# Two tables of zeros and ones: at which steps the row-maximum matmuls are issued in a cross-attention block

## The chip, the cores and the metric

The kernel runs on one core of a Trainium2 chip. The metric is device time in microseconds for one execution, smaller is better. It has five engines that run their own instruction streams and meet at semaphores: TensorE (PE in the profile, PEld for its weight loads), VectorE (DVE), ScalarE (ACT), GpSimd (POOL) and SyncE (SP), which here issues the DMAs.

## The reference, cut to what matters

A decoder layer in float32 for 4 sequences of 512 tokens with 256 features: self-attention with a dynamic convolution, cross-attention to a context of 1601 tokens, and a mixture of experts, each with a residual and a layer norm behind it. The change lies in the cross-attention:

```python
q = (x @ w_q).reshape(b, n, 16, 64)
kv = (context @ w_kv).reshape(b, m, 2, 16, 64)      # m = 1601
k, v = (kv[:, :, 0], kv[:, :, 1])
attn = jnp.einsum('bnhd,bmhd->bhnm', q, k) * 64 ** -0.5
attn = jax.nn.softmax(attn, axis=-1)                # over the 1601 keys
out = jnp.einsum('bhnm,bmhd->bnhd', attn, v).reshape(b, n, 1024)
return out @ w_out + b_out
```

## The kernel before

**Rounds and blocks.** The cross-attention goes through 16 rounds (4 batches by 4 groups of four heads), after an opening stretch that prepares the first. A round has two *blocks*, one for each pair of heads: `p` is 0 in the first block and 1 in the second. Rounds 1 and 2, then 3 (which ends a batch and prepares the next one's context), then 4, and so on, come out of one loop over batches; round 0 and the last have forms of their own. In a block the 1601 keys are taken in 13 tiles of up to 128, t = 0 to 12.

**Steps.** Each engine walks through the same list of steps and does its part of each, in that order, so the list fixes the order on every engine at once. The list is written by `block()`. Its steps:

- `S t`: scores of key tile t for both heads, eight matmuls of 512 columns into one of two PSUM buffers `ps_s` (L842). ScalarE then takes exp(t) of them into `xa_pexp` (L942). S needs the exp of two tiles before.
- `PV t`: the exponentials times the values (L856), accumulated in `ps_pv`; GpSimd adds the same exponentials to `xa_total` (L1001), for the softmax's sum. PVs come in twos behind odd t.
- `K c`, `Q`: projections of keys (four pieces of 402 columns, c = 0 to 3) and queries for the *next* block (L827). ScalarE copies the high half (L953, L959), VectorE subtracts it for the low half (L1048, L1054). K0, Q and K1 stand at the end of the block before, K2 and K3 behind t = 1.
- `MX`: a matmul of 402 columns for one head, one key piece c and one quarter q of the queries (L887). VectorE takes the maximum of each row of it (L1060). The maxima give the shift of the softmax of the next block. There are 32 for a block, in 16 pairs (one for each head of the pair). I call the pairs M0 to M15: M0 to M3 are key piece 0, M4 to M7 piece 1, and so on.
- `SH`: the maxima of the block, turned into a row (L895), at its end.
- `V t`: projections of the values, second block only, two behind each odd t from 3 on; ScalarE copies them (L977).
- `RS`: the sum over partitions of `xa_total` of the block before (L910), at t = 3 ahead of the PVs. Then, behind S4, S5, S6 and S7: `R1`, four reciprocals of 128 columns on VectorE (L1075), `R2`, the product of the attention's output with them (VectorE, L1080), behind S7 as well, `R3` (ScalarE, L967) and `R4` (VectorE, L1083) behind S8. `OP`: two output projections behind S9 (L827); VectorE adds them to `X` (L1090).
- In a round that ends a batch the first block also splits the next context: `CX 0` behind t = 5 (ScalarE, then GpSimd L1012) and `CX 1` behind t = 8 (ScalarE, then VectorE L1040). `WA` (behind t = 10 of the first block) and `WB` (behind t = 6 of the second) do the same for the weights, on ScalarE and GpSimd.

**The ring.** K, Q, MX, SH, V, RS and OP share three PSUM banks `ps_ring` in turn. TensorE waits for the bank's last reader before it writes there, with the first weight load of the step, and everything behind it on TensorE waits too:

```python
RING = 3
...
def take_bank(n):
    r = n.slot()
    need(pe, drained[r], n.of("ring%d" % r))
    return r
```

**Where the pairs go.** `block()` takes the pairs from their list in order: `MX_BEFORE[t]` of them ahead of `S t` and `MX_BEHIND[t]` directly behind it, ahead of K, RS, PV, V and the R steps of that t:

```python
for t in range(MT):
    some(MX_BEFORE[t])
    steps.append(("S", p, t))
    some(MX_BEHIND[t])
    before, behind = more.get(t, ((), ()))
    steps.extend(before)
    if t % 2 == 1 and t >= 3:
        steps += [("PV", p, t - 3), ("PV", p, t - 2)]
    steps.extend(behind)
```

All blocks but the last round's second take their pairs through these tables. The opening stretch has its own order, with a pair or two ahead of each V step and the last two pairs together at its end.

Of the kernel before, what the change touches and what calls it, by code (L numbers as in the profile page):

```python
# [520 lines left out]
NPB = 7  # L521


MX_BEFORE = (0, 0, 1, 0, 0, 0, 0, 0, 0, 0, 1, 0, 1)
MX_BEHIND = (1, 1, 1, 1, 1, 1, 1, 1, 1, 1, 1, 1, 1)


def pexp_buffer(t):
# [24 lines left out]
def block(p, more, maxima, tail):  # L553
# [4 lines left out]
    def some(k):  # L558
        for _ in range(k):
            if maxima:  # L560
                steps.extend(maxima.pop(0))
# [6 lines that stand above are left out]
# [1098 lines left out]
```

## Time and profile before

| | |
|---|---|
| device time, median of 3 runs | 2013.0 us (2012.76 to 2015.64) |
| the profiled execution | 2013.0 us; span from first to last instruction 2011.3 us |
| mean granted TensorE clock over the span | 0.923 |
| TensorE matmuls busy | 1737.2 us (86%), 10682 |
| TensorE weight loads busy | 1215.7 us (60%), 10682 |
| GpSimd busy | 1329.7 us (66%), 711 |
| VectorE busy | 1188.0 us (59%), 2046 |
| ScalarE busy | 833.1 us (41%), 1228 |

The cross-attention's rounds run from about 278 to 1720 us. Busy time of matmuls counts each until its modelled end, so neighbours overlap and short waits are covered by the end of the one before; the start times are exact. In a timeline, equal instructions that follow each other are one row: its start, the time until the last one's end, and xcount. Brackets at the end of a row give the idle time of the engine before it and what ended it; a row without them had none. Times in one block are best read from the start of its S0.

### The profile page before, as it was taken

Reading aid. Unit: us, or ns where it says so; the run is one execution under the profiler, and the core shown is the slowest. Engines: PE = TensorE matmul, PEld = TensorE weight load, DVE = VectorE, ACT = ScalarE, POOL = GpSimd, SP = SyncE. Lnnn points to the kernel's source line nnn. Section 1 sums busy time; section 2 is a strip of 40 time slices with the busy share of each in tenths; the row PEclk is TensorE's granted clock in tenths of the full one; section 3 lists DMA queues with packets and bytes.
Section 4 is the critical chain, followed back from the end, with each engine's and each line's share of the span. In section 5 each row is a group of like instructions: output and inputs, shape, how many; then the busy total and the mean of one; then the engine's idle time right before and its main releaser. Section 6 shows DMA issues by size and latency. Waiting matters only on the chain. (4 is left out here: it accounts for less than half of the span.)

```text
span 2011.3 us, 32713 instructions
## 1 busy us (share of the span) xinstructions
PE 1737.2 (86%) x10682; PEld 1215.7 (60%) x10682; DVE 1188.0 (59%) x2046; ACT 833.1 (41%) x1228; POOL 1329.7 (66%) x711
## 2 busy tenths in 40 slices
PE   7553599999999999999999999999999998419990
PEld 5442466666656666675666666566666664408980
DVE  5787555556565656556565666655565663643435
ACT  3111234445444544444444544454444443314440
POOL 3988437677676767676675676676776678454544
PEclk8776699999999999999999999999999999559995
DMA  6000200000200000010000001000000000321223
GB/s 189 1 21 21 84 1 22 1 22 0 75 1 22 20 4 22 0 53 22 22 1 23 1 21 53 22 22 1 22 1 22 16 1 1 126 94 61 69 64 128
DMA packets 37813, 68.09 MB, mean 34 GB/s; under 512 B 3560, under 2 KB 27504, under 8 KB 36656
## 3 DMA queue, kind: packets, MB, share of 16 engines
q1 hardware_dynamic: 33936, 56.12, 8.2%
q0 software_dynamic: 3744, 10.23, 1.6%
q8 instruction: 80, 1.31, 0.3%
q14 instruction: 53, 0.43, 0.1%
HBM read 52.84 MB, written 13.50 MB: 33 GB/s over the span
## 5 line engine op out<-in xcount | busy, mean ns | idle before, releaser
L1001 POOL TENSOR_TENSOR xa_total<-xa_total,xa_pexp 128x1024 f32<-128x1024 f32 (+1 forms) x352 | 858.9, 2440 | 63.9 <-ACT xa_pexp L942 38.6
L1060 DVE TENSOR_REDUCE xa_parts<-ps_ring 128x1 f32<-128x402 f32 x1024 | 532.4, 566 | 268.0 <-PE ps_ring L887 254.7
L942 ACT ACTIVATE xa_pexp<-ps_s 128x1024 f32<-128x1024 f32 (+1 forms) x416 | 426.2, 1026 | 401.1 <-PE ps_s L842 364.9
L856 PE MATMUL ps_pv<-xa_pexp,xa_v 128*64 128x512 f32 (+1 forms) x1664 | 399.7, 604 | 0.0
L887 PE MATMUL ps_ring<-xa_k_hi,xa_q_hi 64*128 64x402 f32 x1024 | 244.5, 377 | 7.5 <-DVE xa_parts L1060 5.2
L856 PEld LDWEIGHTS ps_pv<-xa_pexp,xa_v 128*64 128x64 f32 (+1 forms) x1664 | 106.1, 136 | 181.8 <-issue 143.0
L842 PE MATMUL ps_s<-xa_q_hi,xa_k_hi 64*128 64x512 f32 (+1 forms) x832 | 202.2, 437 | 3.3 <-DVE xa_k_lo L1048 1.4
L1048 DVE TENSOR_TENSOR xa_k_lo<-ps_ring,xa_k_hi 128x402 fp32r<-128x402 f32 (+1 forms) x128 | 73.7, 576 | 217.9 <-ACT xa_k_hi L953 217.9
L887 PEld LDWEIGHTS ps_ring<-xa_k_hi,xa_q_hi 64*128 64x128 f32 x1024 | 148.9, 186 | 79.2 <-issue 23.8
L1001 POOL TENSOR_TENSOR xa_total<-xa_pexp 128x1024 f32<-128x1024 f32 x32 | 76.4, 2387 | 163.3 <-ACT xa_pexp L942 161.9
L842 PE MATMUL ps_s<-xa_q_neg,xa_row_one 64*128 64x512 f32 (+1 forms) x832 | 179.9, 393 | 0.0
L842 PE MATMUL ps_s<-xa_q_lo,xa_k_hi 64*128 64x512 f32 (+1 forms) x832 | 179.3, 392 | 0.0
L842 PE MATMUL ps_s<-xa_q_hi,xa_k_lo 64*128 64x512 f32 (+1 forms) x832 | 179.1, 392 | 0.0
L977 ACT COPY xa_v<-ps_ring 128x256 f32<-128x256 f32 (+1 forms) x208 | 77.5, 373 | 186.1 <-PE ps_ring L827 184.2
L1075 DVE RECIPROCAL xa_inv<-xa_sums 128x128 f32<-128x128 f32 x128 | 120.0, 942 | 26.9 <-ACT xa_sums L964 26.9
L1016 POOL TENSOR_TENSOR xa_wa_lo<-wa_raw,xa_wa_hi 128x1536 fp32r<-128x1536 f32 x17 | 59.0, 3473 | 103.8 <-ACT xa_wa_hi L987 103.8
L842 PEld LDWEIGHTS ps_s<-xa_q_hi,xa_k_hi 64*128 64x128 f32 (+1 forms) x832 | 82.1, 182 | 67.0 <-issue 40.0
L827 PEld LDWEIGHTS ps_ring<-xa_wa_hi,xa_ctx_hi 128*128 128x128 f32 (+1 forms) x416 | 62.6, 186 | 64.1 <-issue 60.9
L842 PEld LDWEIGHTS ps_s<-xa_q_neg,xa_row_one 64*128 64x128 f32 (+1 forms) x832 | 91.5, 181 | 14.4
L842 PEld LDWEIGHTS ps_s<-xa_q_lo,xa_k_hi 64*128 64x128 f32 (+1 forms) x832 | 91.2, 181 | 14.2
L1020 POOL TENSOR_TENSOR xa_wb_lo<-wb_raw,xa_wb_hi 128x512 fp32r<-128x512 f32 x16 | 22.0, 1376 | 116.2 <-ACT xa_wb_hi L990 116.2
L953 ACT CAST xa_k_hi<-ps_ring 128x402 fp32r<-128x402 f32 (+1 forms) x128 | 63.3, 495 | 79.5 <-PE ps_ring L827 79.5
(263 smaller groups left out, 3011.7 us busy)
## 6 DMA issues: line engine op xcount, KB each, us to landing
wa_raw<-in_pack_a SPq DMA_DIRECT2D x17, 768.0 KB, 4.4
ex_w_raw<-in_pack_e SPq DMA_DIRECT2D x8, 1026.0 KB, 5.3
ctx_raw<-in_ctxT SPq DMA_DIRECT2D x4, 1601.0 KB, 8.5
wb_raw<-in_pack_b SPq DMA_DIRECT2D x16, 256.0 KB, 2.6
ex_w_hi<-ybuf SPq DMA_DIRECT2D x8, 512.0 KB, 8.4
sa_xT<-in_xT SPq DMA_DIRECT2D x8, 256.0 KB, 6.1
X<-in_x SPq DMA_DIRECT2D x1, 2048.0 KB, 11.6
x_hi<-sa_x1s_hi SPq DMA_DIRECT2D x16, 128.0 KB, 2.1
```

The costliest lines, as they stand in the source:

```text
L827: ins = nc.tensor.matmul(out, w, x, start=q == 0, stop=q == len(terms) - 1)
L842: ins = nc.tensor.matmul(ps_s[0:m, t_of(n), h, :], kk[half(h)], qq[half(h), :], start=q == 0, stop=q == 3)
L856: ins = nc.tensor.matmul(ps_pv[half(h), :], v[0:m, t, at:at + XD], pexp[0:m, buf, h, :], start=t == 0, stop=t == MT - 1)
L887: nc.tensor.matmul(ps_ring[:, r, 0:CW], q_hi[p][half(h), q * P:(q + 1) * P], k_hi[p][half(h), KC0[c]:KC0[c] + CW], start=True, stop=True)\
L942: nc.scalar.activation(pexp[0:m, buf], ps_s[0:m, (p * MT + t) % 2], ACT.Exp, scale=XD ** -0.5)\
L953: nc.scalar.copy(k_hi[p][:, KC0[c] + skip:KC0[c] + CW], ps_ring[:, r, skip:CW])\
L977: nc.scalar.copy(v[0:rows(t), t, :], ps_ring[0:rows(t), r, 0:4 * XD]).then_inc(drained[r], 1)
L1001: nc.gpsimd.tensor_tensor(total[p][0:m], first, pexp[0:m, buf], ALU.add).then_inc(s["add_done"], 1)
L1016: nc.gpsimd.tensor_tensor(wa_lo[:], wa_raw[:], wa_hi[:].bitcast(F32), ALU.subtract)\
L1048: nc.vector.tensor_tensor(k_lo[p][:, cols], ps_ring[:, r, skip:CW], k_hi[p][:, cols].bitcast(F32), ALU.subtract).then_inc(drained[r], 1)
L1060: nc.vector.tensor_reduce(parts[:, h, q, c:c + 1], ps_ring[:, r, 0:CW], AX.X, ALU.max)\
L1075: nc.vector.reciprocal(inv[:, cs], sums[:, cs]).then_inc(s["inv_ready"], 1)
```

## The change

Only the two tables change. The number of pairs in a block stays 16, the pairs' own order stays, and so do all other steps.

```diff
-MX_BEFORE = (0, 0, 1, 0, 0, 0, 0, 0, 0, 0, 1, 0, 1)
-MX_BEHIND = (1, 1, 1, 1, 1, 1, 1, 1, 1, 1, 1, 1, 1)
+MX_BEFORE = (0, 0, 0, 0, 1, 0, 0, 1, 0, 0, 1, 0, 1)
+MX_BEHIND = (0, 1, 1, 1, 1, 1, 1, 1, 1, 1, 1, 1, 1)
```

The order that results, up to where both are the same again (| marks what stands at one t; PV, V and R steps left out):

```
before: S0 M0 | S1 M1 K2 K3 | M2 S2 M3 | S3 M4 RS | S4 M5 | S5 M6 | S6 M7    | S7 M8 | S8 M9
after:  S0    | S1 M0 K2 K3 |    S2 M1 | S3 M2 RS | M3 S4 M4 | S5 M5 | S6 M6 | M7 S7 M8 | S8 M9
```

In the second block two PVs and two Vs stand behind the pair of t = 3, 5 and 7; in the first block two PVs.

## Rows read from the trace of the kernel before

**Rows 1.** Busy time by stage: an ordinary round, then one that ends a batch.

```profile
1183.00:1272.00 89.00, 88.78 (x563) 59.28 (x562) 53.83 (x94) 42.58 (x59) 62.82 (x26) 1.00 0.08 30
541.00:637.00 96.00, 91.01 (x563) 60.98 (x562) 59.00 (x95) 45.42 (x61) 68.18 (x27) 0.96 0.07 23
```

**Rows 2.** Timeline of TensorE, round 6, first block (S0 at 817.87).

```profile
817.87 0.51 PE L842 MATMUL ps_s<-xa_q_hi,xa_k_hi 64*128 64x512 f32 x2
...
820.63 0.64 PE L827 MATMUL ps_ring<-xa_ctx_hi,xa_wb_hi 128*128 128x402 f32 x2
...
823.04 0.62 PE L887 MATMUL ps_ring<-xa_k_hi,xa_q_hi 64*128 64x402 f32 x2
...
824.32 0.91 PE L887 MATMUL ps_ring<-xa_k_hi,xa_q_hi 64*128 64x402 f32 x2
...
826.38 1.08 PE L910 MATMUL ps_ring<-xa_total,ones 128*64 128x512 f32 x4
827.28 1.89 PE L856 MATMUL ps_pv<-xa_pexp,xa_v 128*64 128x512 f32 x8
829.11 0.50 PE L842 MATMUL ps_s<-xa_q_hi,xa_k_hi 64*128 64x512 f32 x2
...
830.14 0.35 PE L887 MATMUL ps_ring<-xa_k_hi,xa_q_hi 64*128 64x402 f32 x2
830.33 0.39 PE L842 MATMUL ps_s<-xa_q_hi,xa_k_hi 64*128 64x512 f32 x2
...
831.25 0.35 PE L887 MATMUL ps_ring<-xa_k_hi,xa_q_hi 64*128 64x402 f32 x2
831.54 1.94 PE L856 MATMUL ps_pv<-xa_pexp,xa_v 128*64 128x512 f32 x8
...
835.83 1.94 PE L856 MATMUL ps_pv<-xa_pexp,xa_v 128*64 128x512 f32 x8
...
840.44 1.94 PE L856 MATMUL ps_pv<-xa_pexp,xa_v 128*64 128x512 f32 x8
```

**Rows 3.** Timeline of VectorE in the same block.

```profile
830.53 1.06 DVE L1060 TENSOR_REDUCE xa_parts<-ps_ring 128x1 f32<-128x402 f32 x2 [3.19 <-PE ps_ring L887]
831.51 0.94 DVE L1075 RECIPROCAL xa_inv<-xa_sums 128x128 f32<-128x128 f32 x1
832.37 0.99 DVE L1060 TENSOR_REDUCE xa_parts<-ps_ring 128x1 f32<-128x402 f32 x2
...
838.70 0.83 DVE L1080 TENSOR_TENSOR xa_att<-xa_pv_sb,xa_inv 128x512 f32<-128x512 f32 x1 [0.19 <-DVE xa_inv L1075]
...
840.58 1.73 DVE L1083 TENSOR_TENSOR xa_att_lo<-xa_att,xa_att_hi 128x512 fp32r<-128x512 f32 x1
```

**Rows 4.** Timeline of GpSimd: in that block, and in the second block.

```profile
831.68 10.07 POOL L1001 TENSOR_TENSOR xa_total<-xa_total,xa_pexp 128x1024 f32<-128x1024 f32 x4 [0.89 <-ACT xa_pexp L942]
...
856.78 7.34 POOL L1001 TENSOR_TENSOR xa_total<-xa_total,xa_pexp 128x1024 f32<-128x1024 f32 x3
...
880.42 17.84 POOL L1001 TENSOR_TENSOR xa_total<-xa_total,xa_pexp 128x1024 f32<-128x1024 f32 x7
```

**Rows 5.** Second block (S0 at 857.85): timeline of TensorE, then of VectorE.

```profile
857.85 0.50 PE L842 MATMUL ps_s<-xa_q_hi,xa_k_hi 64*128 64x512 f32 x2
...
868.76 0.51 PE L827 MATMUL ps_ring<-xa_wa_hi,xa_ctx_hi 128*128 128x256 f32 x2
...
870.38 0.50 PE L842 MATMUL ps_s<-xa_q_hi,xa_k_hi 64*128 64x512 f32 x2
...
878.69 1.94 PE L856 MATMUL ps_pv<-xa_pexp,xa_v 128*64 128x512 f32 x8
...
881.56 1.80 DVE L1080 TENSOR_TENSOR xa_att<-xa_pv_sb,xa_inv 128x512 f32<-128x512 f32 x1 [0.19 <-DVE xa_inv L1075]
```

**Rows 6.** Timeline of TensorE: end of the opening stretch, then top of round 5.

```profile
268.77 1.56 PE L887 MATMUL ps_ring<-xa_k_hi,xa_q_hi 64*128 64x402 f32 x4
...
731.09 0.45 PE L887 MATMUL ps_ring<-xa_k_hi,xa_q_hi 64*128 64x402 f32 x1 [1.21 <-DVE xa_parts L1060]
```

## The prediction, written before the change was run

> **What bounds the kernel now.** I read the stages first. In an ordinary round of the cross-attention TensorE's matmuls fill 88.78 of 89 us at full clock [rows 1]. But a matmul counts as busy until its modelled end, so that figure can't show a short stall; the starts in the timeline can. The Trainium skill ("Perfetto Trace Analysis", Identifying the Most-Contended Engine) says the same of matmul busy time: it calls it a bad measure of what is left. By the busy row alone no order of the same work could matter and the change would be worth 0; by the starts it isn't.
>
> The starts of one block [rows 2], as times from S0 of the first block (817.87): K2 behind M0 and M1 at 2.76, M3 6.45, RS 8.51, PV0 9.41, S4 11.24. Elsewhere an S step takes 0.92 behind an MX pair (830.33 to 831.25), 1.03 behind anything else (829.11 to 830.14), and an MX pair 0.19 ahead of an S, 0.29 ahead of a PV; from PV2 to PV4 it is 4.29, of which two S and two pairs take 2.42, so two PVs 1.87. M3 stands at 0.91 where a pair stands at 0.35: its second half waited for a bank. VectorE needs 1.06 for a pair of maxima and starts 0.39 after TensorE does (830.14, 830.53) [rows 2, 3]. A pair and an S take TensorE 1.11, so VectorE just keeps up, until k_lo or a reciprocal gets in between. With three banks, one MX may be ahead of a pair that isn't reduced, no more. Four MX in a row show it: 1.56 us, where a pair takes 0.35 [rows 6].
>
> **The change, part by part.** Sixteen pairs stay sixteen, and every instruction stays: the sum holds only waits. From M8 on the order is as before. M0 goes from behind S0 to behind S1, M1 behind S2, M2 behind S3; M3 to ahead of S4 and M4 behind it; M5 behind S5, M6 behind S6, and M7 ahead of S7, where nothing separates it from M6: a burst of four.
>
> *Start of the block (gain).* From the durations above: S0 1.03, S1 0.93, M0 0.28, K2 and K3 2.41 (820.63 to 823.04), S2 1.03, M1 0.19, S3 0.93, M2 0.28 bring RS to 7.08. K0, Q, K1, K2 and K3 have long been drained where their banks come up. RS's bank held M1's second half, reduced at 6.07+1.06=7.13, so RS starts at 7.16. RS 0.90, PV0 and PV1 1.82, M3 0.19: S4 at 10.07, against 11.24. Then S4 0.93, M4 0.19, S5 0.92, M5 0.28, PV2 and PV3 1.87: S6 at 14.26, against 15.54 (PV2 at 831.54, so 13.67, and the same 1.87). Gain 1.28.
>
> The second block puts V0, V1 behind PV1 and V2, V3 behind PV3 and has M0 and M1 unhindered today; at 1.61 for the two V steps (868.76 to 870.38) the same additions give S6 17.48 after its S0 (857.85) against 18.42, which is its PV4 at 20.84 less the same 2.42. Gain 0.94.
>
> *The burst (loss).* With S6 at 14.26, M6 starts at 15.29; VectorE reduces it from 15.68, its first half to 16.25. M7's first half takes the third bank at 15.48; its second half needs M6's first bank: 16.30 where it would have started at 15.57. S7 16.39, M8 17.41. On VectorE R1(2) stands between M6 and M7 as it does today between pairs: it starts 0.98 after the pair, the next pair 0.86 after that (830.53, 831.51, 832.37) [rows 3]. M7 is thus reduced from 17.52, its first half until 18.04, and M8's second half needs that bank: 18.09. PV4 follows 0.37 later: 18.46, where today it is 835.83-817.87=17.96. S6 to PV4 takes 4.20 in place of 2.42 (17.96-15.54), a loss of 1.78; of it 0.19 is the pair that was moved here. Net +0.50 in the first block. In the second the V copies are done in time, so the loss is the same: +0.84 (PV4 is at 878.69-857.85=20.84 today) [rows 5].
>
> *What is late next.* VectorE reads two SBUF tensors in R2 (xa_att) and R4 (xa_att_lo), and both end about 0.55 after the add that GpSimd is in. An add takes 2.45 (three in 7.34); the third of the four from 831.68 ends at 839.0 and R2 (838.70, 0.83) at 839.53; the fourth ends at 841.75 and R4 at 842.31; in the second block the first add ends at 882.9 and R2 at 883.36, so it takes 1.80 there [rows 3 to 5]. I take this for the rule here. After: the first of those four adds waits for exp4 and starts 2.57 behind S4, thus at 12.64, and the fourth runs from 20.0 to 22.4. VectorE has M7 and M8 from 17.52 to 19.5, R1(3) to 20.33, and asks for R2 at 20.53, inside the fourth add. R2 ends at 22.95 instead of 21.66. M9's reduction is behind it, 22.9 to 23.4, and M10's second half needs that bank: 23.47, PV6 at 23.84. Today PV6 is at 840.44-817.87=22.57, so +1.27. GpSimd is then idle and R4 takes some 0.7 for 1.73, so OP doesn't wait. In half of the rounds up to 0.3 comes back at X behind OP, where M11 waits today too: I take +1.15.
> The Trainium skill ("GPSIMD Engine Reference", Specifications) lists SBUF interfaces that GpSimd shares with VectorE, with contention for VectorE instructions that have two SBUF inputs; the trace agrees, R2 taking 0.83 or 1.80 by where the add stands. If contention were a share of a rate and not a full wait, R2 would end near 21.7 and the sum would be the +17 of the second rival below.
>
> In the second block GpSimd's adds wait behind the split of WB for exp6, whose S6 is 0.94 early: they start at 21.6 instead of 22.57, and R2 (asked for at 23.7) ends at 24.6 instead of 25.5: no wait on M9. R2 holds the second add until 26.8, the third runs to 29.3. R4 hangs on exp8 and is asked for near 28.0 (an estimate, 0.8 later than today): it ends at 29.8, and M10's bank is free at 30.3, where V7 wants it at 30.23. With that wait of 0.1 the block ends 0.93 late.
>
> *Other places.* In three rounds that end a batch (96 us against 89 [rows 1]) OP waits for R4 behind two long splits of the context. These hang on exp8, thus on S8, which is 0.5 late, and on the adds that they meet, which can hold them 0.7 more: +1.2 (bounds 0.5 to 2, if the slower clock behind that wait lasts longer). In two rounds VectorE returns late to the top of its loop and M1 waits 1.21 [rows 6]; M0 behind S1 hides all but 0.24, worth -2.1 for both. The first round has no RS and no reciprocals in its first block: -0.1. The last second block has no maxima. RS needs GpSimd's last add of the block before, which ends 6.3 after the second block's S0 (856.78 and 7.34, less 857.85) [rows 4, 5]; RS moves from about 8.2 to 7.16, so that cover shrinks from 1.9 to 0.9. Each exp has two S steps' time, and none is late by these sums. No DMA is moved.
>
> **Sum.** First blocks: 12 x 1.15 = 13.8, 3 x 1.2 = 3.6, -0.1. Second blocks: 15 x 0.93 = 14.0. Late returns -2.1. Together +29.2. The profiled execution took 2013.0, which is the median: 2042.2.
>
> **Rivals.**
> *The gain at the start is all there is.* If the burst of four were covered (a fourth free bank, or VectorE ahead), each first block would win 1.28, each second 0.94: 16 x 1.28 + 15 x 0.94 + 2.1 = 37, so 1976. For it: the waits at M3 and M1 are real. Against: the four MX at 1.56. It decides if M7's second half starts less than 0.4 behind its first and M8's isn't held. 0.05.
> *Bursts cost, but R2 isn't caught by the fourth add* (VectorE 0.5 earlier, or the adds later). Then first blocks 12 x 0.5, 3 x 0.5, second 15 x 0.84, -2.1: +18, with M10's present wait gone +17: 2030. 0.20.
> *Nothing measurable.* TensorE is already busy 99.8% and what is won at the start is lost at the burst. It needs the loss to be 1.1 instead of 1.78. 0.05.
> *Worse.* Where TensorE stands longer its granted clock falls: the stretch behind OP's wait is the one at 0.96 [rows 1]; or RS comes to wait for the last add. 31 blocks x 0.4 more: 2054. 0.12.
> *The forecast*: 0.58.
>
> **Numbers.** 2042, its own range 2036 to 2048 (0.2 per block either way). The range runs from the second rival with one us below it to just short of the worst: 2028 to 2052. A measurement of this kernel tells about 0.2% (4 us) from no change. Slower 0.90 (forecast, second rival, worst), same 0.05, faster 0.05.
>
> **What would show it.** Right: S4 near 10.1 and S6 near 14.3 after a first block's S0, M3 with no gap; M7's halves 0.8 apart, M8's 0.7 apart; R2 (L1080) near 2.4 in first blocks and near 0.9 in second; L1083 shorter in first blocks; rounds of 91 instead of 89. Wrong: M7's halves close together, R2 still at 0.83, RS waiting for xa_total, or an S waiting for xa_pexp, of which I count none.

## The result, and the profile after

| kernel | device time, median | runs | ratio to before (95% interval) |
|---|---|---|---|
| before | 2013.44 us (2012.76 to 2015.64) | 4 | |
| after | 2050.27 us (2048.43 to 2052.01) | 4 | 1.0186 (1.0175 to 1.0199) |

The changed kernel is 36.8 us (1.9%) slower. The forecast was 2042.0 (2028 to 2052): the direction and the whole range held, but the time lies above the forecast's own narrower range of 2036 to 2048, and the loss was 7.6 us larger than the 29.2 that were summed. The profiled execution of after took 2053.94 us, span 2052.2, at a mean granted clock of 0.919 (before: 0.923). It is 3.7 above its median, and already 4.2 us later than before's where round 0 starts (282.1 us against 277.9), ahead of every changed block. The kernels of the experiments have the same opening stretch, and their profiled executions start round 0 some 3 to 5 us earlier than this one, so I take that for a difference between executions. So what follows compares lengths of blocks, and not points in time.

**Stages.** Busy time by stage of after, an ordinary round and then one that ends a batch, which answers to [rows 1] (columns: window, its length, then busy time and instructions of PE, PEld, DVE, ACT and POOL, then the granted clock):

```profile
1209.00:1300.70 91.70, 89.17 (x564) 58.89 (x562) 54.00 (x95) 42.60 (x59) 62.46 (x26) 1.00 0.08 29
552.00:649.90 97.90, 90.08 (x564) 59.96 (x562) 58.78 (x96) 45.33 (x61) 67.76 (x27) 0.97 0.06 22
```

Taken from S0 to S0, without the windows' rounding, the ordinary round is 91.70 us where it was 89.14, and the one that ends a batch 97.78 where it was 96.13. The ordinary one is 2.56 longer for the same matmuls, at the same clock of 1.00. TensorE has 2.53 us without a busy matmul in it, where it had 0.22 before; so inside one stage the busy row does show most of the loss. What it doesn't show is the room that was there: the kernel without the burst, further down, does the same round in 87.62 us, 1.5 less than the one in which TensorE looked 99.8% busy.

**Waits.** The wait list (what waited, for whom; total us, times, mean us) names the place. Before:

```profile
PE ps_ring L887 <- DVE xa_parts L1060: 5.2, 5, 1.2
PEld ps_ring L887 <- DVE xa_parts L1060: 20.6, 52, 1.6
```

After:

```profile
PE ps_ring L887 <- DVE xa_parts L1060: 31.4, 73, 0.6
PEld ps_ring L887 <- DVE xa_parts L1060: 58.9, 77, 1.0
```

MX matmuls stood still 5 times for a reduction that had to free a bank, and now do so 73 times. The 52 waits of the weight loads in before are mostly short ones that the end of the matmul ahead covers, as at M3 in [rows 2]; they don't show in the line of PE. (What the waits cost is not 31 us, since others went away at the start of the blocks.)

**The first block.** Timeline of TensorE in after, round 6, first block, S0 at 834.57; it answers to [rows 2]:

```profile
834.57 0.51 PE L842 MATMUL ps_s<-xa_q_hi,xa_k_hi 64*128 64x512 f32 x2
...
841.90 1.08 PE L910 MATMUL ps_ring<-xa_total,ones 128*64 128x512 f32 x4 [0.18 <-DVE xa_parts L1060]
...
844.62 0.45 PE L887 MATMUL ps_ring<-xa_k_hi,xa_q_hi 64*128 64x402 f32 x2
844.91 0.40 PE L842 MATMUL ps_s<-xa_q_hi,xa_k_hi 64*128 64x512 f32 x2
...
849.08 0.51 PE L842 MATMUL ps_s<-xa_q_hi,xa_k_hi 64*128 64x512 f32 x2
...
850.12 0.53 PE L887 MATMUL ps_ring<-xa_k_hi,xa_q_hi 64*128 64x402 f32 x3
851.14 0.45 PE L887 MATMUL ps_ring<-xa_k_hi,xa_q_hi 64*128 64x402 f32 x1 [0.49 <-DVE xa_parts L1060]
...
852.26 0.34 PE L887 MATMUL ps_ring<-xa_k_hi,xa_q_hi 64*128 64x402 f32 x1
852.91 0.44 PE L887 MATMUL ps_ring<-xa_k_hi,xa_q_hi 64*128 64x402 f32 x1 [0.31 <-DVE xa_parts L1060]
853.29 1.94 PE L856 MATMUL ps_pv<-xa_pexp,xa_v 128*64 128x512 f32 x8
...
857.31 0.34 PE L887 MATMUL ps_ring<-xa_k_hi,xa_q_hi 64*128 64x402 f32 x1
858.19 0.44 PE L887 MATMUL ps_ring<-xa_k_hi,xa_q_hi 64*128 64x402 f32 x1 [0.54 <-DVE xa_parts L1060]
858.56 1.94 PE L856 MATMUL ps_pv<-xa_pexp,xa_v 128*64 128x512 f32 x8
```

Taken from S0: S4 is at 10.34 where it was at 11.24 [rows 2], and S6 at 14.51 where it was 15.54. That is the gain at the start of the block. M3 (844.62) now takes 0.29 and shows no gap. Then the burst: M6 and M7's first half stand as three in a row at 850.12, M7's second half waits 0.49 and comes at 851.14, M8's halves (852.26, 852.91) are 0.65 apart. Where no bank is waited for, both halves of a pair stand in one row, as M3's at 844.62. PV4 is at 18.72, where it was at 17.96. After that M10's halves (857.31, 858.19) are 0.88 apart, and PV6 is at 23.99 instead of 22.57.

VectorE in the same block, which answers to [rows 3]:

```profile
851.49 0.94 DVE L1075 RECIPROCAL xa_inv<-xa_sums 128x128 f32<-128x128 f32 x1
852.35 1.96 DVE L1060 TENSOR_REDUCE xa_parts<-ps_ring 128x1 f32<-128x402 f32 x4
854.22 0.94 DVE L1075 RECIPROCAL xa_inv<-xa_sums 128x128 f32<-128x128 f32 x1
855.35 2.29 DVE L1080 TENSOR_TENSOR xa_att<-xa_pv_sb,xa_inv 128x512 f32<-128x512 f32 x1 [0.19 <-DVE xa_inv L1075]
857.57 1.05 DVE L1060 TENSOR_REDUCE xa_parts<-ps_ring 128x1 f32<-128x402 f32 x2
858.54 0.68 DVE L1083 TENSOR_TENSOR xa_att_lo<-xa_att,xa_att_hi 128x512 fp32r<-128x512 f32 x1
```

VectorE isn't idle through the burst: a reciprocal, four reductions (M7 and M8), a reciprocal, and R2 0.19 behind it. R2 (L1080) is asked for at 20.78 from S0 and takes 2.29, where it took 0.83. R4 (L1083) takes 0.68 where it took 1.73 [rows 3].

GpSimd in after, in that block and in the second, which answers to [rows 4]:

```profile
847.37 9.73 POOL L1001 TENSOR_TENSOR xa_total<-xa_total,xa_pexp 128x1024 f32<-128x1024 f32 x4 [0.73 <-ACT xa_pexp L942]
...
897.84 12.90 POOL L1001 TENSOR_TENSOR xa_total<-xa_total,xa_pexp 128x1024 f32<-128x1024 f32 x5
```

The four adds end at 857.10 and R2 ends at 857.64, that is 0.54 behind the last of them. An add takes 2.4 (9.73 for four), so the fourth started near 854.7; R2, asked for at 855.35, met it and not the third. That is the second half of the loss.

**The second block.** Timeline of TensorE in after, S0 at 875.96, which answers to [rows 5]:

```profile
875.96 0.50 PE L842 MATMUL ps_s<-xa_q_hi,xa_k_hi 64*128 64x512 f32 x2
...
883.23 1.08 PE L910 MATMUL ps_ring<-xa_total,ones 128*64 128x512 f32 x4
...
893.69 0.49 PE L842 MATMUL ps_s<-xa_q_hi,xa_k_hi 64*128 64x512 f32 x2
...
895.73 0.45 PE L887 MATMUL ps_ring<-xa_k_hi,xa_q_hi 64*128 64x402 f32 x1 [0.49 <-DVE xa_parts L1060]
...
897.50 0.45 PE L887 MATMUL ps_ring<-xa_k_hi,xa_q_hi 64*128 64x402 f32 x1 [0.33 <-DVE xa_parts L1060]
897.88 1.94 PE L856 MATMUL ps_pv<-xa_pexp,xa_v 128*64 128x512 f32 x8
...
906.55 0.50 PE L827 MATMUL ps_ring<-xa_wa_hi,xa_ctx_hi 128*128 128x256 f32 x2
```

VectorE in the same block:

```profile
899.94 0.81 DVE L1080 TENSOR_TENSOR xa_att<-xa_pv_sb,xa_inv 128x512 f32<-128x512 f32 x1 [0.19 <-DVE xa_inv L1075]
...
904.23 1.78 DVE L1083 TENSOR_TENSOR xa_att_lo<-xa_att,xa_att_hi 128x512 fp32r<-128x512 f32 x1 [0.41 <-ACT xa_att_hi L967]
```

S6 is at 17.73 (before 18.42), M7's second half waits 0.49, M8's 0.33, and PV4 is at 21.92 (before 20.84): 1.08 late. R2 takes 0.81 instead of 1.80 and delays nobody; R4 takes 1.78.

**By block.** Length from one S0 to the next, after less before, in the two profiled executions:

| blocks | change each, us | sum, us | predicted sum |
|---|---|---|---|
| first, ten ordinary rounds | +1.30 to +1.42, mean 1.37 | +13.7 | 10 x 1.15 = 11.5 |
| first, rounds 5 and 9 (VectorE returned late before) | -0.02, +0.20 | +0.2 | 2 x 1.15 - 2.1 = +0.2 |
| first, rounds 3, 7, 11 (end of a batch) | +0.45, +1.09, +1.65 | +3.2 | +3.6 |
| first, round 0 | +0.24 | +0.2 | -0.1 |
| second, all but the last | +1.13 to +1.65, mean 1.25 | +18.7 | 15 x 0.93 = 14.0 |
| second, last round | +0.83 | +0.8 | 0 |
| all | | +36.9 | +29.2 |

The blocks sum to 36.9, and the medians differ by 36.8: the whole change of time lies in these blocks.

### The profile page after: what moved, and what is told of

Same layout as the page of the kernel before. It is cut to its first block and busy times, and to the rows that moved or that the text cites. A ratio compares the mean times of both kernels' runs of the same rounds, so it can differ in the third digit from the quotient of the medians.

```text
span 2052.2 us, 32755 instructions
## 1 busy us (share of the span) xinstructions
PE 1746.8 (85%) x10682; PEld 1212.3 (59%) x10682; DVE 1191.0 (58%) x2046; ACT 832.0 (41%) x1228; POOL 1323.0 (64%) x711
## 5 line engine op out<-in xcount | busy, mean ns | idle before, releaser
L887 PE MATMUL ps_ring<-xa_k_hi,xa_q_hi 64*128 64x402 f32 x1024 | 235.0, 377 | 32.7 <-DVE xa_parts L1060 31.4
L887 PEld LDWEIGHTS ps_ring<-xa_k_hi,xa_q_hi 64*128 64x128 f32 x1024 | 142.7, 186 | 118.2 <-DVE xa_parts L1060 58.9
L842 PE MATMUL ps_s<-xa_q_hi,xa_k_hi 64*128 64x512 f32 (+1 forms) x832 | 194.0, 433 | 3.6 <-DVE xa_k_lo L1048 2.8
L842 PE MATMUL ps_s<-xa_q_neg,xa_row_one 64*128 64x512 f32 (+1 forms) x832 | 174.4, 393 | 0.0
L842 PE MATMUL ps_s<-xa_q_hi,xa_k_lo 64*128 64x512 f32 (+1 forms) x832 | 173.7, 392 | 0.0
L842 PE MATMUL ps_s<-xa_q_lo,xa_k_hi 64*128 64x512 f32 (+1 forms) x832 | 173.5, 391 | 0.0
L827 PE MATMUL ps_ring<-xa_wa_hi,xa_ctx_hi 128*128 128x256 f32 (+1 forms) x416 | 96.7, 314 | 0.1
L842 PEld LDWEIGHTS ps_s<-xa_q_neg,xa_row_one 64*128 64x128 f32 (+1 forms) x832 | 86.1, 181 | 16.0
L842 PEld LDWEIGHTS ps_s<-xa_q_lo,xa_k_hi 64*128 64x128 f32 (+1 forms) x832 | 85.9, 181 | 16.0
## 6 DMA issues: line engine op xcount, KB each, us to landing
X<-in_x SPq DMA_DIRECT2D x1, 2048.0 KB, 11.5
```

The lines of the kernel that those rows point to most:

```text
L827: ins = nc.tensor.matmul(out, w, x, start=q == 0, stop=q == len(terms) - 1)
L842: ins = nc.tensor.matmul(ps_s[0:m, t_of(n), h, :], kk[half(h)], qq[half(h), :], start=q == 0, stop=q == 3)
L887: nc.tensor.matmul(ps_ring[:, r, 0:CW], q_hi[p][half(h), q * P:(q + 1) * P], k_hi[p][half(h), KC0[c]:KC0[c] + CW], start=True, stop=True)\
```

## Experiments

The theory on test is the prediction's: an earlier start of each block wins about a microsecond; the burst of four (M6 and M7 with no other matmul between) loses more, since three banks and a VectorE of about 1 us for a pair can't take it; and R2, asked for later, falls into GpSimd's next add and waits for its end, which holds M10. Its rivals are that the burst is all, or that the adds are all, or that R2 shares a rate with GpSimd and doesn't wait for a whole add. Two sets of runs were made, each with its own runs of before beside it (median 2012.95 of 10, and 2013.5 of 11). Blocks are compared between profiled executions, by their lengths.

### The burst without the earlier start, and the earlier start without the burst

First kernel, an edit of the kernel before: the pair that stood ahead of S2 goes ahead of S7, and MX_BEHIND stays as it was. M0 to M3 then stand directly behind S0 to S3:

```diff
-MX_BEFORE = (0, 0, 1, 0, 0, 0, 0, 0, 0, 0, 1, 0, 1)
+MX_BEFORE = (0, 0, 0, 0, 0, 0, 0, 1, 0, 0, 1, 0, 1)
```

> Only the burst of the change, against the kernel before: M7 ahead of S7 directly behind M6, and M0 stays behind S0; the one pair that the old table had ahead of S2 goes behind it. Theory (the burst costs, through the ring and then through R2): first blocks: S4 near 10.5 after S0, PV4 near 19.0, R2 (L1080) caught by the fourth add and near 2.3 us, +1.6 per first block; second blocks +1.3; the late return of VectorE in rounds 5 and 9 is not hidden and stays: 2013 + 12x1.6 + 3x1.2 + 15x1.35 = 2056, that is a little slower than the change as a whole (2050). Rival (the later start M0 behind S1 is what costs): 2013 to 2018.

Measured: 2058.74 us (2057.97 to 2060.05), ratio 1.0228 (1.0211 to 1.0245), the slowest of all and 3 above the 2056 expected. First blocks of ordinary rounds are +1.64 to +1.73 against before, second blocks +1.0 to +1.5 and mostly +1.3, and rounds 5 and 9, where M0 is again behind S0, lose as the others do (+1.49, +1.97). Timeline of TensorE, round 6, first block:

```profile
833.94 0.51 PE L842 MATMUL ps_s<-xa_q_hi,xa_k_hi 64*128 64x512 f32 x2
...
844.50 0.51 PE L842 MATMUL ps_s<-xa_q_hi,xa_k_hi 64*128 64x512 f32 x2
...
850.85 0.45 PE L887 MATMUL ps_ring<-xa_k_hi,xa_q_hi 64*128 64x402 f32 x1 [0.49 <-DVE xa_parts L1060]
...
853.00 1.94 PE L856 MATMUL ps_pv<-xa_pexp,xa_v 128*64 128x512 f32 x8
```

S4 is at 10.56 and PV4 at 19.06, and M7's second half again waits 0.49. From S6 to PV4 it is 4.20, as in after. So the burst costs the same without the earlier start. What after wins by M0 behind S1 is 0.3 us a first block, 0.1 a second, and the 3.3 of rounds 5 and 9. Most of the gain at S4 (11.24 to 10.56) comes from having one pair fewer ahead of RS, and that is what moves the pair into the burst.

Second kernel, after with the pair that stood ahead of S7 put ahead of S6. The order is then M5, two PVs, M6, S6, M7, S7, M8, so no two pairs are neighbours:

```diff
-MX_BEFORE = (0, 0, 0, 0, 1, 0, 0, 1, 0, 0, 1, 0, 1)
+MX_BEFORE = (0, 0, 0, 0, 1, 0, 1, 0, 0, 0, 1, 0, 1)
```

> Only the later start of the change and no burst: M0 behind S1 to M2 behind S3, M3 S4 M4, S5 M5, then M6 ahead of S6 and M7 behind it, so no two pairs are neighbours. Theory: S4 at 10.35 as in the changed kernel; second blocks -0.5 against before (PV4 near 20.3 after S0). First blocks: PV4 near 17.5, and R2 is asked for at about 20.05 when the fourth add starts at 20.14. If R2 gets in ahead of it, first blocks are -0.8: total near 1993. If it is caught, it lasts 2.3 to 3 us and PV6 is at 24.0 as in the changed kernel: total near 2022. Rival (the burst is not the cause and the later start is): 2045 to 2050.

Measured: **1987.33 us** (1985.59 to 1992.37), ratio 0.9878 (0.9861 to 0.9894): it beats both kernels. It is 6 below the 1993 expected. Against before, first blocks of ordinary rounds are -0.89 to -0.96, second blocks mostly -0.5 to -0.6; rounds 5 and 9 win more (-2.19, -2.07), and so do two of the three batch-end rounds (-2.00, -1.64, -0.86). Against after ordinary blocks are -2.3 and -1.8. Timeline of TensorE, round 6, first block:

```profile
807.74 0.51 PE L842 MATMUL ps_s<-xa_q_hi,xa_k_hi 64*128 64x512 f32 x2
...
823.48 0.53 PE L887 MATMUL ps_ring<-xa_k_hi,xa_q_hi 64*128 64x402 f32 x2
...
825.05 1.94 PE L856 MATMUL ps_pv<-xa_pexp,xa_v 128*64 128x512 f32 x8
```

VectorE and then GpSimd in the same block:

```profile
827.77 0.69 DVE L1080 TENSOR_TENSOR xa_att<-xa_pv_sb,xa_inv 128x512 f32<-128x512 f32 x1 [0.19 <-DVE xa_inv L1075]
```

```profile
820.56 10.15 POOL L1001 TENSOR_TENSOR xa_total<-xa_total,xa_pexp 128x1024 f32<-128x1024 f32 x4 [0.74 <-ACT xa_pexp L942]
```

The pair at 823.48 (M7) has its halves together, in one row; PV4 is at 17.31 from S0, 1.41 ahead of after's. R2 is asked for at 20.03, not 20.78, and takes 0.69: it comes in before the fourth add starts. In the wait list the 31.4 us of after have become

```profile
PE ps_ring L887 <- DVE xa_parts L1060: 2.0, 3, 0.7
```

One table entry thus holds the whole loss and more. Both steps of the theory follow from it, since without the burst R2 isn't late either. The next runs take the two apart.

### Shorter adds on GpSimd, under both tables

In both kernels GpSimd's adds behind the first of a block take half the columns, so the kernel leaves the softmax's sum incomplete for the other half:

```diff
-            nc.gpsimd.tensor_tensor(total[p][0:m], first, pexp[0:m, buf], ALU.add)...
+            w = N if t == 1 else N // 2
+            nc.gpsimd.tensor_tensor(total[p][0:m, :, 0:w], first[:, :, 0:w], pexp[0:m, buf, :, 0:w],
+                                    ALU.add)...
```

Before's tables:

> The kernel before with every GpSimd add of a block but the first taken over half of the columns (the sums of the softmax leave the rest out), so an add takes about 1.25 us in place of 2.45. Theory (R2 and R4 wait for the add that GpSimd is in): R2 and R4 fall to 0.7 to 1.0 us, M10's present wait of 0.24 goes; TensorE is the bound otherwise: 2005 to 2011, most of it in the three rounds that end a batch. Rival (R2's length is its own): R2 unchanged at 0.83 and 1.80.

Measured: 1993.33 us (1992.08 to 1994.28), ratio 0.9902 (0.9885 to 0.9918). That is 12 us below the range expected. Ordinary first blocks are -0.16 to -0.31 against before, second blocks mostly +0.03 to +0.15; the batch-end rounds win 2.6 to 2.9 each, as expected. What the expectation left out is the last second block, which must wait for the adds at its end: RS starts at 28.49 from its S0 instead of 40.26, and the block is 11.8 shorter. VectorE, round 6, first block (S0 at 816.03):

```profile
836.85 0.69 DVE L1082 TENSOR_TENSOR xa_att<-xa_pv_sb,xa_inv 128x512 f32<-128x512 f32 x1 [0.19 <-DVE xa_inv L1077]
```

R2 takes 0.69 here and 0.70 in the second block, where it took 0.83 and 1.80: its length was not its own. R4 takes 0.69 in the first block; in the second it meets an add that has just begun and takes 1.63, which is again until 0.55 behind that add's end.

After's tables:

> The changed kernel with the same half adds. Theory: the burst's own waits stay (M7's halves 0.8 apart, M8's 0.65), but R2 is near 0.8 and M10's wait of 0.9 goes, so first blocks are +0.4 to +0.7 instead of +1.4 against the half-add kernel before, second blocks +0.9 to +1.1 instead of +1.2: the difference of the two half-add kernels is 20 to 26 us instead of 37. Rival (R2's lateness and M10's wait come from VectorE's own order, not from GpSimd): the difference stays at 35 to 38 us.

Measured: 2007.77 us (2006.09 to 2009.68), ratio 0.9972 (0.996 to 0.9983). Against the kernel with before's tables and the same adds: ordinary first blocks +0.57 to +0.64 (0.78 in the last round), second blocks mostly +0.9 to +1.0; batch-end rounds -1.83 each, rounds 5 and 9 -0.8; all first blocks together -0.6, all second +14.6. So the change costs 14.4 us with short adds, where it costs 36.8 with full ones. I had expected 20 to 26: the two block forms came as expected, but the batch-end rounds, which I had counted as losing, win. There OP waits 1.91 instead of 3.06, and the mean granted clock of these blocks is 1.00 instead of 0.96. GpSimd and then VectorE, round 6, first block:

```profile
838.69 1.27 POOL L1002 TENSOR_TENSOR xa_total<-xa_total,xa_pexp 128x512 f32<-128x512 f32 x1 [0.85 <-ACT xa_pexp L942]
```

```profile
840.32 0.69 DVE L1082 TENSOR_TENSOR xa_att<-xa_pv_sb,xa_inv 128x512 f32<-128x512 f32 x1 [0.19 <-DVE xa_inv L1077]
```

The last add is over 0.36 before R2 is asked for, and R2 takes 0.69. M7's and M8's waits stay (halves 0.83 and 0.65 apart), M10's wait is gone. The earlier start and the burst together are thus +0.6 in a first block, and R2 in the fourth add is the other 0.8 of the 1.4. Neither is all.

### R2 behind S8 instead of S7

After with one step moved, in first blocks only; nothing is left out and the adds are whole:

```diff
-            7: ([], [("R1", p, 3), ("R2", p)]), 8: ([], [("R3", p), ("R4", p)]),
+            7: ([], [("R1", p, 3)] + ([] if p == 1 else [("R2", p)])),
+            8: ([], ([("R2", p)] if p == 1 else []) + [("R3", p), ("R4", p)]),
```

(`p` is here the pair of heads whose output is divided, that of the block before: `p == 1` stands in a first block.)

> The changed kernel with one step moved: R2 of the first block goes from behind S7 to behind S8, so on VectorE it stands behind M9's reductions instead of ahead of them. No work is left out. Theory (M10's second half waits because M9's reduction is queued behind R2, and R2 behind the fourth add): R2 is asked for near 23.0, when the fourth add (20.1 to 22.5) is over and GpSimd idle, takes 0.7; M10's wait of 0.9 goes, PV6 near 23.0 instead of 24.0; OP then waits for R4 until about 25.2 instead of starting at 25.87: -0.65 in 12 first blocks, 2050 - 8 = 2042. Rival (M10's wait has nothing to do with R2): unchanged or later, 2050 or more.

Measured: 2044.11 us (2043.94 to 2044.45), ratio 1.0154 (1.0137 to 1.0171). Ordinary first blocks -0.69 to -0.80 against after, second blocks mostly 0 to +0.05; batch-end rounds, which the expectation left out, +1.67, +0.60 and +1.27. OP starts 1.1 later in them (31.96 from S0 against 30.88, first of the three). GpSimd, then VectorE, round 6, first block:

```profile
842.22 9.71 POOL L1002 TENSOR_TENSOR xa_total<-xa_total,xa_pexp 128x1024 f32<-128x1024 f32 x4 [0.74 <-ACT xa_pexp L943]
```

```profile
852.41 0.68 DVE L1081 TENSOR_TENSOR xa_att<-xa_pv_sb,xa_inv 128x512 f32<-128x512 f32 x1
```

The adds end at 851.93 and R2 starts at 852.41: 0.68 us. M9 is reduced ahead of it, M10 doesn't wait, PV6 is 0.95 earlier than in after. So the size of the adds wasn't the point in the run before, only whether R2 meets one: the same 0.7 comes back with whole adds.

### The third reciprocal out of the burst

After with `R1(2)` moved from behind S6 to behind S7, next to `R1(3)`, in both blocks. It had stood on VectorE between M6's and M7's reductions:

```diff
-    ... 6: ([], [("R1", p, 2)]), 7: ([], [("R1", p, 3), ("R2", p)]), ...
+    ... 7: ([], [("R1", p, 2), ("R1", p, 3), ("R2", p)]), ...
```

> The changed kernel with one step moved: the reciprocal R1(2) goes from behind S6, between M6 and M7 on VectorE, to behind S7, next to R1(3), in both blocks. Theory: M7's wait for M6's bank stays (halves 0.83 apart) and M8's wait of 0.66 goes, so PV4 is 0.65 early in both blocks. In the second block this is kept: -0.65. In the first block R2 is asked for later, still inside the fourth add, and ends at 23.1 as before, so PV6 stays at 24.0 and nothing is won: 2050 - 15x0.65 = 2040. Rival (M8's wait is of the ring and not of the reciprocal): no change, 2050. Rival (all waits add up): 2050 - 30x0.65 = 2030.

Measured: 2043.05 us (2042.9 to 2044.3), ratio 1.0151 (1.0134 to 1.0168). The time is near the 2040 expected, and half of the reasons are wrong. First blocks of ordinary rounds are unchanged (-0.03 to +0.05), as the theory has it: the burst's loss shrinks, but R2 still ends behind the fourth add (20.99 to 23.12). What was gained came from the batch-end rounds (-1.5, -2.9, -3.4), where OP starts 2.4 earlier and two of the three blocks have a mean granted clock of 0.96 instead of 0.93, and from the last block (-0.87). Second blocks should have won 0.65 each and lost 0.0 to 0.12 (one 0.40). Timeline of TensorE, round 6, second block, S0 at 870.91:

```profile
870.91 0.50 PE L842 MATMUL ps_s<-xa_q_hi,xa_k_hi 64*128 64x512 f32 x2
...
892.13 1.94 PE L856 MATMUL ps_pv<-xa_pexp,xa_v 128*64 128x512 f32 x8
...
901.54 0.50 PE L827 MATMUL ps_ring<-xa_wa_hi,xa_ctx_hi 128*128 128x256 f32 x2 [0.68 <-DVE xa_parts L1060]
```

VectorE in the same block:

```profile
898.48 2.52 DVE L1083 TENSOR_TENSOR xa_att_lo<-xa_att,xa_att_hi 128x512 fp32r<-128x512 f32 x1 [0.41 <-ACT xa_att_hi L967]
```

PV4 is at 21.22 from S0, 0.70 ahead of after's. But R4, asked for at 27.57 instead of 28.27, takes 2.52 and ends at 30.09, where after's ends at 30.05; the reduction of M10 is behind it, and V7 waits 0.68 for that bank and starts at 30.63, where after's starts at 30.59. The second block too is timed by GpSimd's adds, through R4. A gain ahead of it ends there.

### The version without the burst, with R2 behind S8

The rule has a price in the other direction. If R2 ends with the add that it meets, moving it back in the fast kernel must lose:

```diff
-MX_BEFORE = (0, 0, 0, 0, 1, 0, 0, 1, 0, 0, 1, 0, 1)
+MX_BEFORE = (0, 0, 0, 0, 1, 0, 1, 0, 0, 0, 1, 0, 1)
```

and the same lines for R2 as above.

> The kernel without the burst (1987 us), with R2 of the first block moved behind S8 as in the other run. There R2 gets in at 20.03, 0.15 ahead of the fourth add. Theory: moved, it is asked for near 21.6, inside the fourth add (20.2 to 22.6), and ends near 23.1; R3 and R4 follow, R4 near 24.5, and OP waits until then instead of starting at 23.57: +1.0 in 12 first blocks, 1987 + 12 = 1999. The same move that helps the changed kernel hurts here. Rival (moving R2 behind M9's reductions is good as such): 1987 or less.

Measured: 2007.45 us (2006.67 to 2008.61), ratio 0.997 (0.9959 to 0.998), 20 slower than without the move. Ordinary first blocks are +0.89 to +1.04, as expected. The total is 8 above the 1999 expected, since the expectation left out the batch-end rounds: they are +3.24, +2.27 and +2.42, with OP 2.4 later and a mean granted clock of 0.89, 0.93 and 0.89 in these blocks instead of 0.96, 0.96 and 0.93. GpSimd, VectorE and TensorE, round 6, first block:

```profile
826.39 9.74 POOL L1002 TENSOR_TENSOR xa_total<-xa_total,xa_pexp 128x1024 f32<-128x1024 f32 x4 [0.73 <-ACT xa_pexp L943]
```

```profile
835.14 1.54 DVE L1081 TENSOR_TENSOR xa_att<-xa_pv_sb,xa_inv 128x512 f32<-128x512 f32 x1
```

```profile
838.11 0.39 PE L828 MATMUL ps_ring<-xa_wa_hi,xa_att_hi 128*128 128x256 f32 x1 [1.01 <-DVE xa_att_lo L1084]
```

The adds end at 836.13 and R2 at 836.68, 0.55 later. R4 and with it OP come late: OP waits 1.01 for `xa_att_lo`. So R2 behind S8 is 0.75 better with the burst and 0.95 worse without it. There is no good place for R2 by itself; what counts is where the adds stand when it is asked for.

## Why the prediction was right, and which terms were off

**Right in direction and whole range, and in the two steps that make the loss; short by 7.6 us, and off in several smaller steps.** At 2050.3 it is nearer to the fourth rival (*Worse*, 2054) than to the forecast, but what that rival needed didn't happen: RS waits for the last add no more than before (8.0 us, twice, in both wait lists), and the clock falls for as long as it did. By its own steps:

- *The gain at the start.* S4 predicted at 10.07, measured 10.34; S6 14.26, measured 14.51. Two terms were too small. RS was put at 7.16, 0.03 behind the end of M1's reductions, and starts at 7.33 (7.27 in the second block), with a wait of 0.18 in its row. The M3 pair was costed at 0.19, as a pair ahead of an S; but it also stands behind a PV, and took 0.29 (844.62 to 844.91). The same two lie in every block of both kinds.
- *The burst.* From S6 to PV4 predicted 4.20, measured 4.21 and 4.19. M7's halves 0.8 apart, measured 0.83; M8's 0.7, measured 0.65. This was the step with the most working in it, and it held to a hundredth. Without the burst the loss is gone (1987.33).
- *R2 is caught by the fourth add.* Asked for at 20.53, lasting 2.4 and ending at 22.95 were predicted; 20.78, 2.29 and 23.07 were measured. The other answer, contention as a share of a rate, was to end near 21.7. The nine traces hold 404 products R2 and R4 that start more than 0.15 us ahead of the end of an add, at any point in it; all 404 end 0.545 to 0.557 behind the add's end, and last 0.70 to 2.83. Where GpSimd does nothing they take 0.67 to 0.69 (145 of them). A length that depends on the add's end alone is a wait, and not a share. The Trainium skill (SBUF — State Buffer, "SBUF: two separate sides") puts it as an exclusive lock between GpSimd's operation and a VectorE operation with two SBUF inputs, held for the whole instruction; these durations agree with that and not with a split of bandwidth.
- *0.3 comes back at X in half of the rounds.* It did not. M11's halves are 0.51 apart behind OP in before and 0.52 in after (round 6), in the other kind of round 0.13 and 0.14 (round 4), and S10 is 1.38 and 1.37 late (28.08 against 26.70, 27.74 against 26.37). This and the two terms above make the ordinary first block 1.37 instead of 1.15.
- *The second block: 0.93, measured 1.25.* The largest miss, 4.7 of the 7.6 us. PV4 came 1.08 late, not 0.84: the same RS and M3 terms, 0.11 and 0.10. The rest is V7, for whose wait I took 0.1: from V6 to OP it is 1.71 in after and 1.51 in before, so about 0.2. The run with R1(2) moved shows that V7 hangs on R4 and R4 on the adds, which I had as a near tie (30.3 against 30.23).
- *Late returns.* -2.1 predicted for the two rounds together, -2.6 measured against ordinary ones; with the burst but M0 back behind S0 they stay (+1.49, +1.97).
- *Batch-end rounds*: +1.2 each predicted, and +0.45, +1.09 and +1.65 measured. The wait is the one that was named, and alike in the three: R4 is asked for at 28.0 from S0 instead of 26.6, takes 2.8 as before, and OP starts at 30.9 instead of 29.5, 1.4 later. What spreads them is the granted clock. TensorE is idle ahead of OP from 25.0 on (before: from 25.6), and in each of these blocks the clock then goes down to 1.2 GHz for a stretch of the same length in both kernels (mean over the block 0.93). It goes down at 28.4, 28.0 and 27.7 in before and at 27.4, 28.7 and 29.7 in after. The more of the slow stretch lies in the wait for OP, the less it costs: the block where it begins at 27.4 loses 0.45, the one at 29.7 loses 1.65. The prediction had the slower clock as something that might last longer; it lasts the same and lies elsewhere. So the mean, 1.06, is the 1.4 at OP less what the clock gave back, which was not foreseen. The experiments moved these rounds most for the same reason: under short adds and after's tables these blocks keep a clock of 1.00 throughout, and they win.
- *The last second block*: 0 predicted, +0.83 measured. It is the clock again. TensorE is idle for 2.88 in both kernels ahead of the last RS, which waits for the adds:

```profile
1711.53 1.08 PE L910 MATMUL ps_ring<-xa_total,ones 128*64 128x512 f32 x4 [2.88 <-POOL xa_total L1001]
```

```profile
1751.66 1.97 PE L910 MATMUL ps_ring<-xa_total,ones 128*64 128x512 f32 x4 [2.88 <-POOL xa_total L1001]
```

The first is before's, at a granted clock of 1.00, the second after's, at 0.50, which is 1.2 GHz: 0.89 more for the same four matmuls. The same step of about 0.9 stands between the runs with RS at 1.08 (R2 moved, R1(2) moved, no burst) and those with it at 1.98 (burst alone, no burst with R2 moved).

Rivals: the gain at the start without a cost was priced at 37 us (1976), and its condition is false, since the burst isn't covered; the kernel without the burst wins 26 (1987.33), an ordinary first block 0.91 instead of 1.28 and a second 0.54 instead of 0.94. Bursts without R2 caught (+17) is near what short adds show (+14.4), in part by luck: that sum has the batch-end rounds as losing 0.5 each, and with short adds they win 1.83. The waits of S steps for an exponential are the same in both wait lists (0.2 us once, their weight loads 14.6 us in 19), and the granted clock of an ordinary round stayed 1.00.

## What to carry over

Where a ring of a few PSUM banks feeds a slower reader, spread its matmuls so that the reader's time fits between any two of them. A table with the same total number can cost 2.3 us in a first block and 1.8 in a second by one pair put next to another. The wait shows in start times and in the wait list; TensorE's busy share shows a part of it, and doesn't show the room that a better order would win. Before moving anything on VectorE, mark its operations with two SBUF inputs and see where GpSimd's long operations stand at the time: R2 asked for at 20.03 ended at 20.72, asked for at 20.78 it ended at 23.07, and the same move of R2 had both signs. Where the granted clock falls beside a long wait of TensorE, see where the slow stretch lies as well as how long the wait is: of two blocks with the same delay one lost 0.45 and the other 1.65. When several chains end close together, read which is next before you count a gain: the second block gave back all of 0.70 at R4.

## What the runs showed of the hardware that I had not expected

R2 and R4 read 128x512 from two SBUF tensors each. Where no add runs beside them, they take 0.67 to 0.69; the 0.83 in before [rows 3] was held already. Their longer durations, up to 2.83, are all a wait for the end of an add, and their own end lies 0.55 behind it, less than their own 0.69: about 0.14 of it lies beside the last of the add, or the add's end in the trace is that much late. Which of the two, these runs don't tell. The 27 that start within the last 0.15 of an add take 0.69 or 0.70. GpSimd waits too: a whole add beside no such product takes 2.33 to 2.42, and the one that begins while R2 is finishing mostly 2.7.
